# Layer 0's q, k and v as three products of rounded high and low parts, x1 transposed through layer 0's bank, and new stage lists

**Profile.** How to read it: one execution, slowest core, us unless ns; L and a number is a source line. 1 busy time by engine, 2 the same in 40 slices (tenths; PEclk the granted TensorE clock), 3 DMA queues, 4 the chain that set the end, 5 groups by cost and what they waited for, 6 DMA issues and landing times.

```text
span 3716.5 us, 90602 instructions
## 1 busy us (share of the span) xinstructions
PE 3579.1 (96%) x31744; PEld 2772.1 (75%) x31744; DVE 3300.1 (89%) x7556; ACT 2581.2 (69%) x7043; POOL 833.5 (22%) x778
## 2 busy tenths in 40 slices
PE   5899999999999999999999999999999999999996
PEld 4677777777777777777777777777777777777775
DVE  3899999999999999999999999999999999999984
ACT  4677777677777777777777767776767777777762
POOL 0121221221222222222212212212212222222221
PEclk7999999999999999999999999999999999999998
DMA  3010110110100100101101101101101001011000
GB/s 108 15 35 17 34 34 17 34 34 17 34 28 23 34 19 31 34 17 34 34 17 34 34 17 34 34 17 34 34 17 34 25 26 34 17 34 34 17 29 9
DMA packets 113440, 107.94 MB, mean 29 GB/s; under 512 B 9216, under 2 KB 113152, under 8 KB 113408
## 3 DMA queue, kind: packets, MB, share of 16 engines
q1 hardware_dynamic: 110736, 107.51, 9.1%
q10 hardware_dynamic: 2672, 0.01, 0.0%
HBM read 90.71 MB, written 16.78 MB: 29 GB/s over the span
## 4 chain that ended last, share of the span: by engine, by line
PE 88%; ACT 6%; issue 2%; DVE 2%; POOL 0%; DMA 0%; ACTq 0%; SPq 0%; POOLq 0%; DVEq 0%
PE G L730 24%; PE O L730 20%; PE SC L730 17%; PE T L730 11%; PE T L815 6%; PE S L730 6%; ACT SC L492 5%; PE G L736 2%; PE S L736 1%; DVE A L671 1%; PE T L736 1%; PE SC L736 1%; ACT oT L446 1%; PE SC L916 0%; ACT PT L439 0%
## 5 line engine op out<-in xcount | busy, mean ns | idle before, releaser
L671 DVE TENSOR_TENSOR A<-PT,M 128x2048 f32<-128x2048 f32 x512 | 1154.4, 2286 | 6.3 <-PE O L730 6.2
L347 POOL TENSOR_TENSOR rs_b<-ve_b,minus_half 128x2 f32<-128x2 f32 x128 | 88.9, 695 | 2106.0 <-DVE ve_b L552 2106.0
L431 ACT ACTIVATE P<-P 128x256 f32<-128x256 f32 x1024 | 515.1, 511 | 1.7 <-DVE P L593 0.9
L730 PE MATMUL O<-A,V 128*32 128x256 f32 x8192 | 495.7, 383 | 7.2 <-DVE V L644 4.7
L730 PE MATMUL G<-w_sb,gT 128*128 128x256 f32 x2048 | 483.4, 380 | 0.9 <-ACT gT L528 0.9
L492 ACT ACTIVATE SC<-SC,nb 128x256 f32<-128x256 f32 x1024 | 467.1, 464 | 7.0 <-DVE nb L649 7.0
L585 DVE CUSTOM_DVE_ANT_0 P<-SC,negm 128x256 f32<-128x256 f32 x1024 | 374.4, 420 | 85.6 <-issue 85.6
L730 PEld LDWEIGHTS G<-w_sb,gT 128*128 128x128 f32 x2048 | 370.8, 191 | 41.3 <-ACT gT L528 1.2
L439 ACT COPY PT<-T 128x512 f32<-128x512 f32 x512 | 307.3, 600 | 122.6 <-PE T L815 115.4
L730 PEld LDWEIGHTS O<-A,V 128*32 128x32 f32 x8192 | 241.7, 110 | 189.9 <-issue 46.4
L815 PE MATMUL T<-ident,P 128*128 128x128 f32 x2048 | 323.2, 281 | 61.1 <-ACT PT L439 57.2
(11 more groups left out here) (128 smaller groups left out, 7807.2 us busy)
## 6 DMA issues: line engine op xcount, KB each, us to landing
xT<-in_xT SPq DMA_DIRECT2D x64, 256.0 KB, 4.2
adj_in<-in_adj SPq DMA_DIRECT2D x64, 256.0 KB, 4.5
xTf<-in_xT SPq DMA_DIRECT2D x64, 256.0 KB, 2.8
adjT_in<-in_adjT SPq DMA_DIRECT2D x64, 256.0 KB, 3.0
xb<-in_x SPq DMA_DIRECT2D x64, 256.0 KB, 3.9
out_x<-r SPq DMA_DIRECT2D x64, 256.0 KB, 2.2
A<-in_L_gnn_Wv SPq DMA_DIRECT2D x4, 256.0 KB, 7.5
gT<-in_L_gnn_W SPq DMA_DIRECT2D x1, 1024.0 KB, 8.5
```

Source lines behind the costliest of these rows:

```text
L431: last = nc.scalar.activation(pb[:, 0:N], pb[:, 0:N], ACT.Exp, bias=pb[:, N:N + 1], scale=-1.0, accum_out=sum0[:, t, u:u + 1])
L671: nc.vector.tensor_tensor(A1[:, :, q, :, :], probs, M1[:, :, :, :], ALU.mult).then_inc(A1_ready, 1)
L730: return nc.tensor.matmul(out_, lhsT, rhs, start=start, stop=stop)
```

**Old kernel.**

| what | value |
|---|---|
| median of 3 runs | 3722.26 us (3720.65 to 3726.45) |
| profiled execution, its own time | 3718.32 us |
| span of the profile | 3716.5 us |
| TensorE matmuls busy | 3579.1 us, 96% |
| VectorE busy | 3300.1 us, 89% |
| ScalarE busy | 2581.2 us, 69% |
| GpSimd busy | 833.5 us, 22% |
| granted TensorE clock, mean | 0.99 |

**Computes.**

```python
# layer 0 (8 heads of 32), adj masks the scores
q, k, v = heads(x @ Wq), heads(x @ Wk), heads(x @ Wv)
e = einsum('whqd,whkd->whqk', q, k); e = where(e >= 0, e, 0.2 * e)
attn = softmax(where(adj[:, None] > 0, e, NEG), axis=-1)
h = einsum('whqk,whkd->whqd', attn, v)
out = layernorm(h, g1, b1)
out = layernorm(concatenate([out, x], -1) @ Wffn.T, g2, b2)
x1 = out + x
# layer 1 (8 heads of 32, 4 relations)
q, k = x1 @ Wq + bq, x1 @ Wk + bk
attn = softmax(q k^T / sqrt(dh))
out = sum over r of (attn * (adj == r)) @ (x1 @ Wv[r] + bv[r])
x2 = ln(x1 + out @ Wo + bo, g1, beta1)
out = ln(x2 + gelu(x2 @ W1 + b1) @ W2 + b2, g2, beta2)      # 1024 wide
```

**Modification.** Layer 0's x is split into a rounded high part (ScalarE, stage x0) and the rest (GpSimd, stage x0); its three weights are split once. q, k and v become three products of parts. x1's transposition goes to the bank S0. oT1 shares at1's buffer. The order lists of all engines are new. Left out of the diff are the declarations of semaphores, the tables of stages, and the slices at the weights' loads.

```diff
@@ -68,28 +68,28 @@
 
 ORDER_TEXTS = {
     "PE": """
-T0.3/1 A1.1.0/3 A1.1.1/3 R0.1/1 A1.1.2/3 A1.1.3/3 A0.0/1 Z1/3 v1.0/2 T0.4/1 S1.1/2 T0.5/1 W1/3 T0.6/1 T0.7/1
-v1.1/2 A0.1/1 H1.1/2 o0/1 X1/3 v1.2/2 T1.1/2 v1.3/2 N0/1 F1.0/3 L0.0/1 k0/0 F1.1/3 L0.1/1 q0/0 F1.2/3
-A1.0.0/2 A1.0.1/2 R0.0/0 v0/0 F1.3/3 x1/1 A1.0.2/2 A1.0.3/2 q1/1 k1/1 F2.0/3 S1.0/1 T0.0/0 F2.1/3 T0.1/0
-F2.2/3 H1.0/1 T0.2/0 F2.3/3 T1.0/1
+Z1/3 T0.3/1 v1.0/2 A0.0/1 W1/3 T0.4/1 S1.1/2 T0.5/1 v1.1/2 T0.6/1 T0.7/1 X1/3 A0.1/1 v1.2/2 o0/1 H1.1/2
+F1.0/3 T1.1/2 v1.3/2 N0/1 F1.1/3 L0.0/1 k0/0 L0.1/1 q0/0 F1.2/3 R0.0/0 A1.0.0/2 A1.0.1/2 A1.0.2/2 A1.0.3/2
+x1/1 F1.3/3 v0/0 k1/1 q1/1 F2.0/3 S1.0/1 F2.1/3 F2.2/3 T0.0/0 H1.0/1 F2.3/3 T1.0/1 T0.1/0 A1.1.0/2 A1.1.1/2
+R0.1/0 T0.2/0 A1.1.2/2 A1.1.3/2
 """,
     "DVE": """
-N0/1 x2/3 T1.0/2 T1.1/2 T1.2/2 m0/0 T1.3/2 F0/1 v1.3/2 V1/2 Y0/1 R0.0/0 R0.1/0 S0.0/0 S0.1/0 R0.2/0 R0.3/0
-x1/1 S0.2/0 T1.4/2 S0.3/0 T1.5/2 S1.0/1 S1.1/1 S1.2/1 S1.3/1 H1.0/1 T1.6/2 T1.7/2 m1/1 r2/3 R0.4/0 R0.5/0
-S0.4/0 S0.5/0 R0.6/0 R0.7/0 S0.6/0 S0.7/0 W1/2 Y1/3 S1.4/1 S1.5/1 v1.0/1 r1/2 S1.6/1 S1.7/1 H1.1/1 X1/2
-v1.1/1 O0/0 v1.2/1
+H1.1/2 T1.0/2 x2/3 O0/1 v1.2/2 N0/1 m0/0 T1.1/2 T1.2/2 T1.3/2 F0/1 v1.3/2 Y0/1 R0.0/0 S0.0/0 R0.1/0 R0.2/0
+V1/2 R0.3/0 x1/1 S0.1/0 T1.4/2 S0.2/0 S0.3/0 T1.5/2 S1.0/1 S1.1/1 S1.2/1 S1.3/1 H1.0/1 T1.6/2 T1.7/2 m1/1
+r2/3 R0.4/0 R0.5/0 R0.6/0 S0.4/0 S0.5/0 W1/2 R0.7/0 S0.6/0 S0.7/0 Y1/3 v1.0/1 r1/2 S1.4/1 S1.5/1 S1.6/1
+S1.7/1 X1/2 v1.1/1
 """,
     "ACT": """
-k1/2 S0.2/1 T0.0/1 S1.0/2 S1.1/2 T0.1/1 S1.2/2 S1.3/2 H1.0/2 S0.3/1 T0.2/1 T1.0/2 T1.1/2 T1.2/2 T1.3/2
-T0.3/1 V1/3 o0.0/1 S0.4/1 S0.5/1 T0.4/1 S0.6/1 T0.5/1 S0.7/1 T0.6/1 S1.4/2 T0.7/1 S1.5/2 S1.6/2 o0.1/1
-H1.1/2 S1.7/2 X1/3 N0/1 F1.0/3 k0/0 F1.1/3 T1.4/2 T1.5/2 T1.6/2 T1.7/2 q0/0 F1.2/3 v0/0 x1/1 F1.3/3 S0.0/0
-S0.1/0 q1/1
+H1.0/2 T0.0/1 S0.2/1 T1.0/2 T1.1/2 T1.2/2 T1.3/2 T0.1/1 S0.3/1 T0.2/1 V1/3 T0.3/1 S0.4/1 S0.5/1 o0.0/1
+S0.6/1 T0.4/1 S0.7/1 T0.5/1 S1.4/2 T0.6/1 S1.5/2 T0.7/1 X1/3 o0.1/1 S1.6/2 S1.7/2 x0/0 H1.1/2 F1.0/3 N0/1
+F1.1/3 T1.4/2 k0/0 T1.5/2 T1.6/2 T1.7/2 q0/0 F1.2/3 x1/1 F1.3/3 S0.0/0 k1/1 v0/0 q1/1 S0.1/0 S1.0/1 S1.1/1
+S1.2/1 S1.3/1
 """,
     "POOL": """
-F0/1 e0/1 Y0/1 r2/3 Y1/3 b1/1 r1/2 X1/2 O0/0
+x0/0 O0/1 F0/1 Y0/1 X1/3 r2/3 e0/0 Y1/3 b1/1 r1/2
 """,
     "SP": """
-load_xTf/1 load_adjT/1 load_x/1 load_xT/0 load_adj/0 Y1/3
+load_xT/0 load_adj/0 load_xTf/1 load_adjT/0 load_x/0 Y1/3
 """,
 }
 ORDERS = {engine: [(name.split(".")[0], *map(int, name.split(".")[1:]), int(lag))
@@ -114,7 +114,7 @@
 
 
         ident = sb("ident", [P, P])
-        wq0, wk0, wv0 = (sb(f"w{a}0_sb", [P, C, D]) for a in "qkv")
+        wq0h, wq0l, wk0h, wk0l, wv0h, wv0l = (sb(f"w{a}0{b}_sb", [P, C, D], F32R) for a in "qkv" for b in "hl")
         wf0 = sb("wf0", [P, 2 * C, D])
         wo1 = sb("wo1_sb", [P, C, D])
         wq1h, wq1l, wk1h, wk1l = (sb(f"w{a}1{b}_sb", [P, C, D], F32R) for a in "qk" for b in "hl")
@@ -140,6 +140,7 @@
         negm = sb("negm", [P, T, N], BF16)
         adjT_in = sb("adjT_in", [P, T, N], I32)
         xT0 = sb("xT0", [P, C, N])
+        xh0, xl0 = (sb(a, [P, C, N], F32R) for a in ("xh0", "xl0"))
         xTf = sb("xTf", [P, C, N])
         q0T, k0T = (sb(a, [P, C, N]) for a in ("q0T", "k0T"))
         V0 = sb("V0", [P, T, D])
@@ -170,7 +171,8 @@
         rsp1 = r1
         x2b = sb("x2b", [P, T, D])
         gT = sb("gT", [P, FC, N])
-        oT1, at1 = (sb(a, [P, C, N]) for a in ("oT1", "at1"))
+        at1 = sb("at1", [P, C, N])
+        oT1 = at1
         x2T = at1
         x2h, x2l = (sb(a, [P, C, N], F32R) for a in ("x2h", "x2l"))
         w1_in = gT[:, :, :].rearrange("p (c a) n -> p c (a n)", c=C)
@@ -179,6 +181,7 @@
         wv1_in = stage[:, 0:C * R * D].rearrange("p (c r d) -> p c r d", c=C, r=R)
         wq1_in, wk1_in = (stage[:, (C * R + C * a) * D:(C * R + C * a + C) * D].rearrange("p (c d) -> p c d", c=C)
                           for a in range(2))
+        wq0, wk0, wv0 = (PT1[:, a, :, :].rearrange("p c d -> p c d") for a in range(3))
         r2 = sb("r2", [P, T, D])
         out_tok = r2
 
...
@@ -300,7 +305,7 @@
 
             def load_xT(n):
                 if later(n):
-                    sp.wait_ge(v0_psum, n)
+                    sp.wait_ge(xl0_ready, n)
                 sp.dma_start(xT0[:, :, :], graph(xT_v, n)).then_inc(xT0_loaded, 16)
                 if not later(n):
                     for dst, src, loaded in early:
@@ -346,6 +351,11 @@
                 pool.wait_ge(var_ready, n + 1)
                 nc.gpsimd.tensor_tensor(rs[:, :], var[:, :], minus_half[:, :], ALU.pow).then_inc(rstd_ready, 1)
 
+            def x0(n):
+                pool.wait_ge(xh0_ready, n + 1)
+                nc.gpsimd.tensor_tensor(xl0[:, :, :], xT0[:, :, :], xh0[:, :, :].bitcast(F32), ALU.subtract)\
+                    .then_inc(xl0_ready, 1)
+
             def e0(n):
                 pool.wait_ge(x_loaded, 16 * (n + 1))
                 if not later(n):
...
@@ -415,6 +425,16 @@
             def q0(n):
                 act.wait_ge(q0_psum, n + 1)
                 nc.scalar.copy(q0T[:, :, :], two(T0)).then_inc(q0_ready, 1)
+
+            def x0(n):
+                act.wait_ge(xT0_loaded, 16 * (n + 1))
+                if later(n):
+                    act.wait_ge(v0_psum, n)
+                nc.scalar.copy(xh0[:, :, :], xT0[:, :, :]).then_inc(xh0_ready, 1)
+                if not later(n):
+                    for high, tile, loaded in ((wk0h, wk0, wk0_loaded), (wq0h, wq0, wq0_loaded), (wv0h, wv0, wv0_loaded)):
+                        act.wait_ge(loaded, 16)
+                        nc.scalar.copy(high[:, :, :], tile).then_inc(w0h_ready, 1)
 
             def k0(n):
                 act.wait_ge(k0_psum, n + 1)
@@ -467,7 +487,7 @@
                     act.wait_ge(wv1_loaded, 16 * R)
                     nc.scalar.copy(wv1h[:, :, :, :], wv1_in).then_inc(w1h_ready, 1)
                 act.wait_ge(xT1_psum, n + 1)
-                nc.scalar.copy(xh1[:, :, :], two(SC[0])).then_inc(xh1_ready, 1)
+                nc.scalar.copy(xh1[:, :, :], two(S0)).then_inc(xh1_ready, 1)
 
             def q1(n):
                 act.wait_ge(q1_psum, n + 1)
@@ -506,7 +526,7 @@
             def V1_(n):
                 act.wait_ge(av1_psum, (n * C + C) * R)
                 if later(n):
-                    act.wait_ge(at1_ready, n)
+                    act.wait_ge(up_psum, n * FB)
                 nc.scalar.copy(oT1[:, :, :], two(O1)).then_inc(oT1_ready, 1)
 
             def X1(n):
...
@@ -569,6 +589,11 @@
                 return last
 
             def m0(n):
+                if not later(n):
+                    for k, (low_, tile, high) in enumerate(((wk0l, wk0, wk0h), (wq0l, wq0, wq0h), (wv0l, wv0, wv0h))):
+                        dve.wait_ge(w0h_ready, k + 1)
+                        nc.vector.tensor_tensor(low_[:, :, :], tile, high[:, :, :].bitcast(F32), ALU.subtract)\
+                            .then_inc(w0l_ready, 1)
                 dve.wait_ge(adj_loaded, 16 * (n + 1))
                 nc.vector.tensor_scalar(negm[:, :, :], adj_in[:, :, :], 0.0, NEG, ALU.is_le, ALU.mult)\
                     .then_inc(negm_ready, 1)
@@ -626,7 +651,7 @@
                         .then_inc(w1l_ready, 1)
                     dve.wait_ge(w1l_ready, 1)
                 dve.wait_ge(xh1_ready, n + 1)
-                low(xl1, SC[0], xh1).then_inc(xl1_ready, 1)
+                low(xl1, S0, xh1).then_inc(xl1_ready, 1)
 
             def m1(n):
                 dve.wait_ge(adjT_loaded, 16 * (n + 1))
@@ -760,26 +785,30 @@
                 return last
 
             def q0(n):
-                pe.wait_ge(xT0_loaded, 16 * (n + 1))
-                if not later(n):
-                    pe.wait_ge(wq0_loaded, 16)
+                pe.wait_ge(xl0_ready, n + 1)
+                if not later(n):
+                    pe.wait_ge(w0l_ready, 2)
                 pe.wait_ge(k0_ready, n + 1)
-                channels(T0, wq0, xT0).then_inc(q0_psum, 1)
+                split_channels(T0, wq0h, wq0l, xh0, xl0).then_inc(q0_psum, 1)
 
             def k0(n):
-                pe.wait_ge(xT0_loaded, 16 * (n + 1))
-                if not later(n):
-                    pe.wait_ge(wk0_loaded, 16)
+                pe.wait_ge(xl0_ready, n + 1)
+                if not later(n):
+                    pe.wait_ge(w0l_ready, 1)
                 if later(n):
                     pe.wait_ge(zf0_ready, n)
-                channels(T0, wk0, xT0).then_inc(k0_psum, 1)
+                split_channels(T0, wk0h, wk0l, xh0, xl0).then_inc(k0_psum, 1)
 
             def v0(n):
-                pe.wait_ge(xT0_loaded, 16 * (n + 1))
-                if not later(n):
-                    pe.wait_ge(wv0_loaded, 16)
+                pe.wait_ge(xl0_ready, n + 1)
+                if not later(n):
+                    pe.wait_ge(w0l_ready, 3)
                 pe.wait_ge(q0_ready, n + 1)
-                nodes(T0, [(xT0[:, c, :], wv0[:, c, :]) for c in range(C)]).then_inc(v0_psum, 1)
```

(22 more changed lines are left out.)

**Predicted.** The prediction took TensorE, busy 96%, to bound the kernel: 3722 us less 61 for shorter products plus 3 for rounding weights gave 3664, shaded to 3660 us for score-bank waits that disappear; range 3630 to 3695 us.

**Effect.** About level: a run takes 0.41% less time than it did.

The changed kernel takes 3707.36 us (median, 3698.35 to 3709.86) against 3720.48 us: ratio 0.9959, 95% interval 0.9946 to 0.9972. That is 13 us faster, where some 60 were forecast (3660 us); the direction was right, and 3707 lies above the stated range of 3630 to 3695. The profiled execution took 3708.42 us, its span is 3706.6 us.

The account below looks back on a forecast made before the run.

Parts of the forecast that it names:

- TensorE bounds the kernel, so shorter products count: Layer 0's q, k and v on TensorE (96% busy): 0.29 to 0.35 us saved each, about 61 us over 64 graphs.
- What is added lies off that path: ScalarE's rounding copy (0.62 us a graph) and GpSimd's subtraction (1.28 us) fit in those engines' room, off TensorE's path.
- the rounding copy: On ScalarE: one added copy of 0.62 us a graph, which can be made well ahead of k.
- the weights' rounding: At the program's start: rounding the weights once costs some 3 us.
- The new lists and x1's own bank shave TensorE's idle time, which cancels what VectorE's waits take: On TensorE: savings from its 137 us idle time were taken to cancel gain lost to waits from VectorE's reduced slack.
- The waits on the score bank that the prediction hoped to save: At the shared score bank: several waits disappear, so the forecast was shaded from 3664 to 3660 us.
- VectorE's work per graph stays as it is: On VectorE: no work added in a graph, where it has 51.6 us (3300.1 over 64).
- the worry that VectorE's slack would run out: On VectorE: with 51.6 us of work in a 55.4 us graph, some gain may come back as waits.
- The strongest counter-case: In the new order TensorE waits 1.2 us per graph on VectorE's masks: about 3735 us; chance of slower 0.08.

**Why the prediction was wrong: the products gave most of what was forecast, and the rest of the change took two thirds of it back.**

**TensorE bounds the kernel, so shorter products count: right, and somewhat too large.** The forecast was 0.95 us a graph, 61 us in all, for k, q and v as three products of parts. Each of them did get shorter: in the chain of work that ended last, k and q take about 1.43 us instead of 1.73. With the new lists, and with the subtraction on GpSimd cut to one column, the products in parts took 3691.27 us and the plain ones 3739.06 us: 48 us, or 0.75 us a graph. The term was mis-sized by 13 us. The traces of the new lists with plain products and with products in parts show where: k with the product ahead of it goes from 3.49 to 3.21 us a graph, q with its neighbours from 4.93 to 4.63, as forecast, but v with layer 1's k behind it only from 3.15 to 3.04. That is 0.11 us instead of 0.3, and the missing 0.2 us times 64 graphs are 13 us. Layer 1's k follows v closely and starts right behind VectorE's low part of x1 (timelines of DVE and PE, kernel after):

```profile
1809.47 0.68 DVE L585 TENSOR_TENSOR xl<-S,xh 128x512 fp32r<-128x512 f32 x1
...
1810.07 0.28 PE L755 MATMUL T<-wv0l_sb,xh 128*128 128x256 f32 x1
1810.28 0.38 PE L755 MATMUL SC<-xh,wk1h_sb 128*128 128x256 f32 x1
1810.50 0.28 PE L755 MATMUL SC<-xh,wk1l_sb 128*128 128x256 f32 x1
```

The first two steps of TensorE behind v's last matmul are 0.21 and 0.22 us instead of 0.12, so v's saving seems to end in that wait; this was read from the trace and not tried by itself. The Trainium skill, "FP8 and Floating Point Precision", section TensorE Precision Notes, says that true FP32 takes four passes; three passes would then be three quarters, 1.30 of 1.73 us, as an estimate. The trace shows 1.43, a smaller gain than that.

**"What is added lies off that path": wrong, for the subtraction.** The prediction looked for room in GpSimd's busy share, 22%. The subtraction's result is in time in the changed kernel, but the 1.28 us in which it runs hold up another engine: VectorE's sum over two numbers (of layer 0's first norm) takes 0.56 us beside it, 0.17 without it, the bias sum behind it comes 0.39 us later, and TensorE waits for that: from the start of layer 1's second scores to the last v product lie 1.59 us instead of 1.30. With the subtraction cut to one column this wait was gone and the kernel took 3691.27 instead of 3707.36 us. The subtraction costs 16 us, a third of what the products give. The other additions were sized rightly: the rounding copy takes 0.64 us and delays nothing that shows, and the weights' rounding makes TensorE's one wait for its first k product 10.0 us instead of 7.1, the 3 us forecast. The Trainium skill, "SBUF — State Buffer", section Who interferes with whom, says that VectorE and GpSimd share a pair of ports, that a two-port mode, which a tensor_scalar can enter, needs it, and that whoever comes second "fully blocks". The trace agrees: the small sum takes 0.56 instead of 0.17 us and ends 0.02 to 0.03 us after the subtraction, graph after graph.

**The new lists and x1's own bank shave TensorE's idle time, which cancels what VectorE's waits take: wrong.** TensorE's idle time rose, from 137 to 150 us. With the new lists, the new bank and the shared buffer, but plain products, the kernel took 3739.06 us against 3722.22 before, 17 us slower (ratio 1.0043, 1.0029 to 1.0057). Layer 0's probabilities pass through one bank, so each transposition waits for ScalarE's copy of the one before. The old list put layer 1's v product (1.57 us) behind the last transposition; the new one leaves only the 0.36 us of a norm's transposition there. These transpositions and those of layer 1's two norms together grow from 5.50 to 6.28 us a graph, and only 0.40 of that comes back at the transposition of the scores' shift. That this place in the list is the reason is read from the traces; no run put the v product back. The waits on the score bank that the prediction hoped to save were small: x1's transposition went from 0.53 to 0.41 us.

**"VectorE's work per graph stays as it is": wrong, yet without a price.** It rose by 108 us, 99 of them at the slopes on layer 0's scores (692 to 883 ns each), which now run beside GpSimd's sums. Moving the first slope out of their way left the time at 3709 us, though VectorE then only waited 65 us for GpSimd one step later. Taking 68 us of other work off VectorE gave 6 us. So the worry that VectorE's slack would run out was not what cost the time with the new lists, the 0.2 us at v apart. With the old lists it was: TensorE waited 31.1 us for VectorE's low part of x1 and 17.3 us for its bias sums, against 6.9 and 4.7 us in the kernel before.

**The strongest counter-case** was a wait of 1.2 us on VectorE's masks and 3735 us. No such wait appeared: the value sums with masks take 7.32 us a graph after and 7.34 before. But the old lists would not have been safer. With them and the products in parts the kernel took 3775.88 us, since the subtraction there falls beside VectorE's mask products and in five of 52 graphs held up layer 0's k for some 6 us, and in the others VectorE's waits just named took what the products gave (56.5 us a graph against 56.33).

**The main cause of the outcome** is that of some 48 us given back by the products, the new lists with their bank and buffer took 16 to 17 (mainly waits of TensorE at transpositions) and GpSimd's subtraction, by blocking VectorE ahead of a sum that TensorE waits for, 16. 48 less 17 less 16 leaves 15 us, and 13 were measured.

**What to carry to other kernels.**

An engine with a low busy share is not free room: ask at which moment the new operation runs, and which operation that it can block (here one of VectorE on two numbers), however tiny, stands in front of something TensorE waits for. A wait is worth what ends last in that one place: 68 us less work on an engine at 92% bought 6 us, and 0.39 us a graph, 25 us, less in the right place bought 16. When a change brings its own order, run the new order with the old operation too; here that run and the one with the subtraction cut short split a net gain of 13 us into a gain and two losses.

**What the runs showed of the hardware that was not expected.**

- GpSimd's 128x512 subtraction, 1.28 us by itself, lasted 10.98 us when it came upon VectorE's products in a row (three of 2.29 us, a mask of 0.42 us, one more product) and ended 1.1 us after the last. By its length it got no turn between them. By the same section of the Trainium skill, "SBUF — State Buffer", a VectorE instruction with two SBUF inputs contends with a GpSimd instruction that reads SBUF, which these are; that the blocked one also stays out between back-to-back instructions is this run's.
- A VectorE operation on 2 numbers per row is held up too: 0.17 us became 0.56 beside GpSimd's subtraction, and over the kernel the mean of this row went from 249 to 430 ns.
- The wait of 6.19 us cost more than its length: these graphs are 7 us longer. The granted clock in the stretches of that kernel says why: TensorE, nearly idle for 6 us, came back at the lower level, 1.2 GHz, for 3.3 us:

```profile
1826.00:1833.00 7.00, 0.87 (x5) 0.41 (x3) 5.89 (x4) 0.89 (x3) 7.00 (x1) 0.75 0.00 0
1833.00:1836.30 3.30, 3.24 (x15) 3.24 (x16) 0.00 (x0) 0.27 (x1) 0.01 (x1) 0.50 0.00 0
1836.30:1845.00 8.70, 8.70 (x91) 7.09 (x90) 4.35 (x11) 7.11 (x12) 3.03 (x3) 1.00 0.00 0
```

The columns are the stretch, its length, busy us (and instructions) of PE, PEld, DVE, ACT and POOL, the granted clock, DMA share and GB/s. The subtraction fills the whole first row on POOL, the clock is at 0.50 in the second and at 1.00 in the third.
